# Wider chunks for the ternary conversion of Wo, and activation loads in two halves

**Profile.** One profiled execution on the slowest core, in us unless ns is written; L12 is line 12 of the kernel. 1 busy time (PEld: TensorE's weight loads), 2 busy tenths in 40 slices (PEclk: granted clock), 3 DMA queues, 4 the chain that ended last, 5 costly groups with the idle time before them and its releaser, 6 DMA issues.

```text
span 5538.3 us, 56420 instructions; the slowest of 8 cores (5479.2 to 5538.3 us)
## 1 busy us (share of the span) xinstructions
PE 3823.3 (69%) x18728; PEld 1764.0 (32%) x18728; DVE 1724.3 (31%) x2933; ACT 1669.7 (30%) x1471; POOL 303.0 (5%) x276
## 2 busy tenths in 40 slices
PE   1799979969999897244443145456888889952068
PEld 1344434434444343123332133342222222222024
DVE  4111110111100001455555456564321111156234
ACT  4111110001111001433333421213556656643421
POOL 0111110001111000000000000000000000000000
PEclk9999999989999998566666577779999999975589
DMA  4999989989987696311112311111000000000566
GB/s 127 86 114 112 112 90 95 116 96 113 112 77 77 65 96 99 112 52 52 52 37 72 90 46 35 44 33 48 11 10 7 7 6 6 6 1 13 82 176 215
DMA packets 1146965, 387.71 MB, mean 70 GB/s; under 512 B 1013696, under 2 KB 1124672, under 8 KB 1134400
## 3 DMA queue, kind: packets, MB, share of 16 engines
q0 software_dynamic: 548608, 161.50, 29.0%
q1 hardware_dynamic: 598080, 222.62, 18.0%
HBM read 480.53 MB, written 41.94 MB: 94 GB/s over the span
## 4 chain that ended last, share of the span: by engine, by line
PE 39%; DMA 25%; DVE 20%; ACT 9%; issue 6%; DVEq 1%; SPq 1%; ACTq 0%; POOLq 0%; POOL 0%
DMA pp_wb<-wq_t 7%; PE f_pg_h L340 6%; PE f_pd_h L386 6%; PE f_pu_h L346 6%; DMA pp_wb<-wo_t 3%; PE c_pse L803 3%; PE c_ppv L807 3%; DMA wo_wb<-wo_t 3%; ACT c_pp L861 2%; PE c_psc L852 2%; PE c_psc L850 2%; PE c_pse L805 2%; PE c_ppv L809 2%; PE b_pkv L621 2%; DVE b_sm L137 2%
## 5 line engine op out<-in xcount | busy, mean ns | idle before, releaser
L861 ACT ACTIVATE c_pp<-c_psc 128x1024 bf16<-128x1024 f32 x640 | 654.7, 1023 | 582.9 <-PE c_psc L852 582.9
L386 PE MATMUL f_pd_h<-hdnT,f_dw_h 128*128 128x512 bf16 x2816 | 623.7, 384 | 74.6 <-DMA f_dw_h<-dw_t 72.0
L340 PE MATMUL f_pg_h<-xnT,f_gw_h 128*128 128x512 bf16 x2816 | 628.6, 382 | 65.3 <-DMA f_uw_h<-uw_t 53.4
L346 PE MATMUL f_pu_h<-xnT,f_uw_h 128*128 128x512 bf16 x2816 | 622.2, 379 | 0.0
L870 DVE TENSOR_TENSOR c_pp<-c_pp,cmask 128x512 bf16<-128x512 bf16 x512 | 217.7, 425 | 798.1 <-ACT c_pp L861 769.2
L718 PE MATMUL b_pq<-b_xqT,qtern 128*128 128x256 bf16 x2048 | 273.1, 294 | 266.5 <-DVE b_qrot L727 257.8
L386 PEld LDWEIGHTS f_pd_h<-hdnT,f_dw_h 128*128 128x128 bf16 x2816 | 276.4, 99 | 413.0 <-issue 93.5
L340 PEld LDWEIGHTS f_pg_h<-xnT,f_gw_h 128*128 128x128 bf16 x2816 | 276.0, 98 | 404.2 <-issue 77.2
L346 PEld LDWEIGHTS f_pu_h<-xnT,f_uw_h 128*128 128x128 bf16 x2816 | 275.1, 98 | 332.7
L599 PE MATMUL b_pkv<-b_xqT,ktern 128*128 128x256 bf16 x1024 | 180.3, 359 | 287.7 <-DVE b_krot L608 270.9
L1012 PE MATMUL e_po<-otern,cqT 128*128 128x512 bf16 x1024 | 228.4, 387 | 194.8 <-DVE otern L505 99.0
(11 more groups left out here) (160 smaller groups left out, 3640.1 us busy)
## 6 DMA issues: line engine op xcount, KB each, us to landing
f_gw_h<-gw_t POOLq DMA_DIRECT2D x88, 512.0 KB, 9.6
f_uw_h<-uw_t POOLq DMA_DIRECT2D x88, 512.0 KB, 14.5
f_dw_h<-dw_t POOLq DMA_DIRECT2D x32, 1408.0 KB, 20.8
b_xch<-x_kv SPq DMA_DIRECT2D x16, 2048.0 KB, 7.8
f_xch<-x_q SPq DMA_DIRECT2D x4, 4096.0 KB, 17.1
pp_wb<-wq_t SPq DMA_DIRECT2D x64, 256.0 KB, 12.9
ffn_scr<-f_ffs_h SPq DMA_DIRECT2D x32, 512.0 KB, 5.0
pp_wb<-wo_t SPq DMA_DIRECT2D x64, 256.0 KB, 13.3
```

What stands on the lines that cost most here:

```text
L340: e.matmul(pg[:, bi, tc * 512:(tc + 1) * 512], gwb[wb][:, dt, :], xnT[:, dt, half * HT + tc * 512: half * HT + (tc + 1) * 512], start=(dt ...
L346: e.matmul(pu[:, bi, tc * 512:(tc + 1) * 512], uwb[wb][:, dt, :], xnT[:, dt, half * HT + tc * 512: half * HT + (tc + 1) * 512], start=(dt ...
L386: e.matmul(pd[:, pb, tc * 512:(tc + 1) * 512], dwb[wb][:, it, :], hdnT[:, it, tc * 512:(tc + 1) * 512], start=(it == 0), stop=(it == NIT - 1))
L861: E("scalar", lambda e, k0=k0, sbk=sbk: e.activation(pp[:, (k0 % 8):(k0 % 8) + 2, :].rearrange("p a b -> p (a b)"), psc[sbk][:], AF.Exp, s ...
```

**Timings so far.**

| | us |
|---|---|
| time, median of 2 runs | 5567.8 (5563.52 to 5572.07) |
| profiled execution, its own time | 5539.94 |
| its span, slowest core (core 6) | 5538.3 |
| spans of all cores | 5479.2 to 5538.3 |
| busy PE / DVE / ACT / POOL | 3823.3 / 1724.3 / 1669.7 / 303.0 |

**Computes.**

```python
def bitlinear(x, W):
    sw = jnp.mean(jnp.abs(W)) + 1e-05
    Wq = jnp.clip(jnp.round(W / sw), -1.0, 1.0) * sw
    sx = 127.0 / jnp.clip(jnp.max(jnp.abs(x), axis=-1, keepdims=True), 1e-05, None)
    xq = jnp.clip(jnp.round(x * sx), -128.0, 127.0) / sx
    return jnp.einsum('bsd,od->bso', xq, Wq)
...
q = bitlinear(x, Wq)   # 2048 -> 16 heads of 128, then rope
k = bitlinear(x, Wk)   # 2048 -> 4 heads of 128, then rope
v = bitlinear(x, Wv)
scores = jnp.einsum('bkgsd,bktd->bkgst', qg, k) * scale   # causal
p = jax.nn.softmax(scores, axis=-1)
out = jnp.einsum('bkgst,bktd->bkgsd', p, v)
return bitlinear(out, Wo)
...
hdn = jax.nn.silu(x @ gate_w.T * gate_s) * (x @ up_w.T * up_s)   # 5632 wide
ffn = hdn @ down_w.T * down_s
...
xn = _layernorm(x)
x = x + attention(xn) + ffn(xn)     # x: (4, 4096, 2048) float32
```

**Modification.** The conversion of Wo goes back to chunks of 128 columns, and the output projection waits for all of `otern`, not for a quarter of it per column group. The row buffers of the projection are set up after the conversion's buffers are released, so they may share memory with them. In the key and value stage and in the query stage, each load of 256 rows of x becomes two loads of 128 rows, each with a semaphore of its own, and the layer norm's first two passes over a tile wait for the load of that tile alone.

```diff
--- before.py
+++ after.py
@@ -82,6 +82,8 @@
     s_const = sem("s_const")
     s_x = [sem("s_x0"), sem("s_x1")]
     s_xb = [sem("s_xb0"), sem("s_xb1"), sem("s_xb2")]
+    s_xc = [sem("s_xc0"), sem("s_xc1"), sem("s_xc2")]
+    s_x2 = [sem("s_x20"), sem("s_x21")]
     s_rope = [sem("s_rope0"), sem("s_rope1")]
     s_mask = sem("s_mask")
     s_wb = [sem("s_wb0"), sem("s_wb1")]
@@ -132,13 +134,14 @@
 
     def emit_ln(xch, stats, wait_load, per_tile_fn=None):
         nt = stats["nt"]
+        wl = wait_load if isinstance(wait_load, list) else [wait_load] * nt
         sm, ssq_, mmean, rstd, nbias = (stats[k] for k in ("sm", "ssq", "m", "rstd", "nb"))
         for t in range(nt):
             E("vector", lambda e, t=t: e.reduce_sum(sm[:, t:t + 1], xch[:, t, :], AX.X),
-              waits=[wait_load, (ve, ve.n)], inc=(ve, 1))
+              waits=[wl[t], (ve, ve.n)], inc=(ve, 1))
             E("scalar", lambda e, t=t: e.activation(stats["junk"][:], xch[:, t, :],
                                                     AF.Square, accum_out=ssq_[:, t:t + 1]),
-              waits=[wait_load, (ac, ac.n)], inc=(ac, 1))
+              waits=[wl[t], (ac, ac.n)], inc=(ac, 1))
         vw, aw = ve.n, ac.n
         E("vector", lambda e: e.tensor_scalar(mmean[:], sm[:], 1.0 / D, None, ALU.mult),
           waits=[(ve, vw), (ac, aw)], inc=(ve, 1))
@@ -430,9 +433,8 @@
     FFN_ST = phase_f()
     phase_fence([(s_fst[0], s_fst[0].n), (s_fst[1], s_fst[1].n)])
 
-    def emit_wquant(w_ap, ocols, dst, stack, tag, nelem, precols=None, marks=None,
-                    oc_max=128):
-        oc = min(oc_max, ocols)
+    def emit_wquant(w_ap, ocols, dst, stack, tag, nelem, precols=None):
+        oc = min(128, ocols)
         nchunks = (ocols + oc - 1) // oc
         wbuf = [sb(f"{tag}_wb{i}", [128, NDT, oc], F32, stack) for i in range(2)]
         acc = sb(f"{tag}_acc", [128, 2], F32, stack)
@@ -506,8 +508,6 @@
                 dst[:, :, c * oc:(c + 1) * oc],
                 tv[:], swb[:, 1:2], None, ALU.mult),
               waits=[(ve, ve.n)], inc=(ve, 1))
-            if marks is not None:
-                marks.append(ve.n)
         return (ve, ve.n)
 
     kv_stack = ExitStack()
@@ -551,11 +551,15 @@
                 for c in range(NCH):
                     cb = c % 2
                     cb3 = c % 3
-                    ldw = (s_xb[cb3], s_xb[cb3].n + 16)
+                    ldw0 = (s_xb[cb3], s_xb[cb3].n + 16)
+                    ldw1 = (s_xc[cb3], s_xc[cb3].n + 16)
+                    ldw = [ldw0, ldw1]
                     E("sync", lambda e, c=c, cb3=cb3: e.dma_start(
-                        out=xch[:, cb3, :, :], in_=x_kv[c * 256:(c + 1) * 256, :]
-                        .rearrange("(t p) f -> p t f", p=128)),
+                        out=xch[:, cb3, 0, :], in_=x_kv[c * 256:c * 256 + 128, :]),
                       waits=[(ve, xch_done[cb3][0]), (ac, xch_done[cb3][1])], inc=(s_xb[cb3], 16))
+                    E("sync", lambda e, c=c, cb3=cb3: e.dma_start(
+                        out=xch[:, cb3, 1, :], in_=x_kv[c * 256 + 128:(c + 1) * 256, :]),
+                      waits=[(ve, xch_done[cb3][0]), (ac, xch_done[cb3][1])], inc=(s_xc[cb3], 16))
                     E("gpsimd", lambda e, c=c, cb=cb: e.dma_start(
                         out=ccks[:, cb, :], in_=cck[:, c * 256:(c + 1) * 256]),
                       waits=[(ve, rope_done[cb])], inc=(s_rope[cb], 16))
@@ -670,11 +674,15 @@
                 pend = [None]
                 for c in range(8):
                     cb = c % 2
-                    ldw = (s_x[cb], s_x[cb].n + 16)
+                    ldw0 = (s_x[cb], s_x[cb].n + 16)
+                    ldw1 = (s_x2[cb], s_x2[cb].n + 16)
+                    ldw = [ldw0, ldw1]
                     E("sync", lambda e, c=c: e.dma_start(
-                        out=xch[:, 0, :, :], in_=x_q[c * 256:(c + 1) * 256, :]
-                        .rearrange("(t p) f -> p t f", p=128)),
+                        out=xch[:, 0, 0, :], in_=x_q[c * 256:c * 256 + 128, :]),
                       waits=[(ve, xch_done[0][0]), (ac, xch_done[0][1])], inc=(s_x[cb], 16))
+                    E("sync", lambda e, c=c: e.dma_start(
+                        out=xch[:, 0, 1, :], in_=x_q[c * 256 + 128:(c + 1) * 256, :]),
+                      waits=[(ve, xch_done[0][0]), (ac, xch_done[0][1])], inc=(s_x2[cb], 16))
                     E("gpsimd", lambda e, c=c, cb=cb: e.dma_start(
                         out=ccqs[:, cb, :], in_=ccq[:, c * 256:(c + 1) * 256]),
                       waits=[(ve, rope_done[cb])], inc=(s_rope[cb], 16))
@@ -979,15 +987,13 @@
         estack = ExitStack()
         with estack:
             otern = sb("otern", [128, NDT, D], BF16, estack)
+            wsub = ExitStack()
+            with wsub:
+                OTOK = emit_wquant(wo_t, D, otern, wsub, "wo", D * D, precols=(96, 64))
             xrow = [sb(f"e_x{i}", [128, D], F32, estack) for i in range(2)]
             frow = [sb(f"e_f{i}", [128, D], F32, estack) for i in range(2)]
             orow = [sb(f"e_o{i}", [128, D], F32, estack) for i in range(2)]
             po = [ps(f"e_po{i}", [128, 512], F32, estack) for i in range(2)]
-            wsub = ExitStack()
-            with wsub:
-                wo_marks = []
-                OTOK = emit_wquant(wo_t, D, otern, wsub, "wo", D * D, precols=(96, 64),
-                                   marks=wo_marks, oc_max=32)
             row_ve = [0, 0]
             po_ac = [0, 0]
             ost_oc = [[0] * 4, [0] * 4]
@@ -1013,7 +1019,7 @@
                                  otern[:, dt, oc * 512:(oc + 1) * 512],
                                  start=(dt == 0), stop=(dt == NDT - 1))
                         for dt in range(NDT)][-1],
-                      waits=[(ac, po_ac[pb]), (ve, wo_marks[16 * oc + 15])], inc=(pe, 1))
+                      waits=[(ac, po_ac[pb]), OTOK], inc=(pe, 1))
                     E("scalar", lambda e, tt=tt, pb=pb, tb=tb, sl=sl: e.activation(
                         orow[tb][:, sl], po[pb][:],
                         AF.Identity, scale=rsxo[:, tt:tt + 1]),
```

**Forecast.** The Wo conversion before the output projection was taken as a path nothing else covers, with TensorE nearly idle. Terms -114.6 + 7.1 - 19.1 = -126.6 us gave 5441 us, range 5415 to 5475.

**Effect.** The edit saved 2.6% of the run time.

The changed kernel is faster: the ratio of its time to the kernel before is 0.974, 95% interval 0.9709 to 0.9771, so about 5423 us beside 5567.8 us. Its timed runs lay between 5401.75 and 5436.42 us, its profiled execution at 5399.11 us. (In other executions of either kernel half of the chip or all of it ran at a lower clock, and in the profiles of two experiments cores 4 to 7 did so during the projection; such times are left out of the comparisons here.)

A forecast was written before the change was run, and what follows sets the result against it.

The forecast's parts named there:

- The conversion of Wo would take as long as that of Wq: Before the output projection: with 128-column chunks the Wo stretch falls from 208.0 to Wq's 93.4 us, 114.6 us less.
- The strongest way to no gain: Conversion of Wo: load and passes one after another, about 13 us per chunk, take the old 208 us; kernel 5575 us.
- Waiting for all of otern: Output projection: two groups of 16 matmuls no longer run ahead of the conversion, giving back 7.1 us.
- The half loads: Query stage: first half lands 3.4 us earlier, one row sum moves ahead; at most 19.1 us over eight chunks.

The follow-up runs named there:

- a second kernel with two narrow buffers: Only the loads of x and their semaphores changed to half loads, against the kernel before, Wo still in 32-column chunks: conversion of Wo 204.0 us, one run 5478.44 us.

**Why the prediction was right.**

The prediction was 5441 us, a sum of 126.6 us off the time; the measured ratio of 0.974 is about 145 us off, 5423 us. The touched stages give 111.4 + 19.6 + 2.7 - 9.0 = 124.7 us, close to the sum and for the reasons given. The other 20 us lie in a stage that the change does not touch (point 6).

1. *The conversion of Wo would take as long as that of Wq, 114.6 us less.* Right: 209.7 us became 98.3 us, 111.4 us less, and Wq takes 98.7 us in the same kernel by the same marks. This is the main cause of the measured gain. With the chunk width changed alone, the conversion took 99.6 us. Nothing covered it: during the conversion TensorE was busy for 12.8 of 197 us before and not at all in 85 us after, at the lower level of its clock (0.52 and 0.50 granted), while it waited for the ternary weight or, before, for ScalarE's evictions behind the conversion.

2. *Why the narrow chunks were slow* the prediction left open, taking the price from Wq's stretch. The runs split it. With 32-column chunks and eight buffers instead of two, the conversion took 163.2 us; with 128-column chunks brought by four 32-column loads, in the same 2 MB of buffers, 162.5 us. So 47 us (41 beside a second kernel with two narrow buffers, 204.0 us) were due to only two loads of 256 KB in flight, each 4.4 us to landing, and 65 us to loading in runs of 128 bytes, which a 32-column slice of a row is, and in four times as many loads. Sixty-four narrow passes showed no cost over sixteen wide ones at that rate of loading, since both kernels took the same time. Loads came at 110 to 115 GB/s in runs of 128 bytes and at 193 GB/s in runs of 512, at about the same busy share of the DMA engines (0.70 to 0.76). The Trainium skill, in "DMA: Bandwidth & Descriptors", section Specifications, puts the smallest transfer for full line rate at 512 bytes. The traces agree in direction. What holds 128-byte runs back is only partly settled. The DMA engines were busy some 1.6 to 1.7 times as long per byte, a rough estimate from rate and busy share, worth 42 to 46 of the 65 us. With half of the short loads issued by GpSimd the conversion took 144.6 us, but GpSimd's loads moved in 3.3 KB packets, so this does not tell the second queue from the larger packets.

3. *The strongest way to no gain, load and all passes of a chunk one after another, about 13 us per chunk,* did not happen: sixteen chunks took 98.3 us, 6.1 us per chunk, as the load of one chunk runs beside the passes of another and VectorE beside ScalarE.

4. *Waiting for all of otern would give 7.1 us back.* Right in kind, a little too large: with the run-ahead put back, the stretch from the end of the conversion to the last eviction fell from 223.4 to 217.3 us, 6.1 us. The whole stage grew by 9.0 us in the two profiles, but its tail behind the last eviction varies between 11 and 23 us from core to core, so 3 of the 9 us are not shown to be the change.

5. *The half loads would give at most 19.1 us, all in the query stage.* Right in size and reason: 19.6 us there, and 22 us with the halves alone on the kernel before, so the bound was passed by 0.5 to 3 us. The reason given was that the first half lands sooner and one of the two row sums moves ahead of the second landing. On two cores the first half landed 5.6 and 6.3 us after its issue and the second 8.1 and 8.3 us, where the whole had taken 8.5 us; the first half gained 2.2 to 2.9 us and not the 3.4 us that were expected, but that is about the 2.3 us of a sum. From the issue of the load to the end of both sums, the eight chunks took 108.6 us before and 89.7 us after on core 6, 18.9 us less. Where the further 0.5 to 3 us come from is not shown. In the key and value stage nothing was counted and 2.7 us were measured, about one sum of 2.3 us; only the first chunk's load waits there.

6. *What the sum did not hold* is the feed-forward stage, 19.6 us shorter in the profile after although no instruction of it was changed. Most of it is TensorE's wait for the up and down weights there, 106.6 us in the profile before and 91.2 us after (medians of the eight cores, 77 to 125 us on single ones). Seven kernels with the same feed-forward code had 2112.0 to 2137.6 us in that stage, the half loads alone, with narrow chunks, among them (2131.3 us); the one profile of the kernel before had 2157.2 us. But the kernel before itself moves as much: in four runs beside the experiments its median core took 5486.4 to 5516.1 us, where its profiled run had 5521.6 us. So the 20 us between 124.7 us and the measured 145 us are most likely this variation; that was not settled by a run made for it. The prediction had no term for it; with the touched stages alone the time would have come out at about 5443 us.

**What to carry to other kernels.**

Price a strided weight load by the length of its contiguous runs and by the bytes in flight, not by its size alone: the same 16.8 MB took 209.7 us in runs of 128 bytes with 512 KB of buffers, 163 us in such runs with 2 MB, and 98.3 us in runs of 512 bytes (and a quarter as many loads) with 2 MB. Before narrowing chunks so that a consumer can start early, check how far it really gets: here TensorE could run two groups ahead, worth 6 us, because the evictions stood behind the conversion in ScalarE's order, and the narrow chunks that allowed it cost 111 us. And where one kernel has the same code at two chunk sizes, the other stretch is the price. The feed-forward stage still reads all four weights for their means in 160 loads of 32 columns, runs of 128 bytes, beside weight loads that TensorE waits for; whether wider chunks would help there was not tried.

**What the runs showed of the hardware.**

Issuing a load on SyncE took a median of 0.37 us when two loads of 256 KB in runs of 128 bytes were in flight with nothing beside them, and 2.1 us when up to eight were allowed, at 110 to 115 GB/s and a DMA share of only 0.70 to 0.76. It also took 2.17 us with two in flight beside GpSimd's weight loads, at a share of 0.95. With half of the loads issued by GpSimd the conversion went from 162.5 to 144.6 us and the share to 0.88; 8.39 MB in runs of 128 bytes were 66048 packets on SyncE's queue and 2560 on GpSimd's. The Trainium skill, in "DMA: Bandwidth & Descriptors", section Issuing engines are not separate DMA queues, says that issuing from several engines saves only the issue time and that this is usually small. For these short runs the trace shows 2.1 us per load, beside 6.6 us to landing, and 18 us saved over the stretch, part of which may be the larger packets.

The DMA share alone does not tell whether loads are slow: it was 0.75 at 193 GB/s with runs of 512 bytes and 0.76 at 115 GB/s with runs of 128 bytes.
